# A two-layer gated attention and expert kernel: scores ahead of heads in the first layer's step, and the late values of the second layer rebuilt

### What does this kernel compute?

```python
# layer 0
x = x + tanh(g_xattn[0]) * attention0(layernorm(x), ctx, ctx)      # 16 heads of 8, biases, window wider than 64
x = x + tanh(g_ffn[0])   * moe_top2(layernorm(x))                  # 8 experts, 128 -> 512 -> 128, gelu, top 2
# layer 1
x = x + tanh(g_xattn[1]) * attention1(ctx, ctx, layernorm(x), mask)  # 16 heads of 8, key mask
x = x + tanh(g_ffn[1])   * moe_depth(layernorm(x))                 # 4 experts, 128 -> 256 -> 128, relu, 1 to 4 of them
```

### Which lines change?

- In a layer-0 step TensorE makes the scores right after the first transposes of probabilities, then turns heads, then tokens; the second turning of tokens comes after the removal of the maxima. ScalarE's order follows, and its copy of the values moves from the end of a step to the head of the next.
- The values of layer 0 are made by 4 matmuls with 128 output rows instead of 8 with 64, and go to the bank of the turned tokens (`bank7`) instead of a bank of the scores.
- VectorE takes the low part of the maxima before the third maximum, normalises the rows for the experts between the maxima of the next step, and the rows of group `k + 2` at the end of the step.
- GpSimd writes the lists at up to six points of a step.
- The late values of a group take 2 matmuls of 128x128 instead of 8 with 64 output rows; the halves of each block of two groups are copied by ScalarE (even sequences) and VectorE (odd), each in two copies. Gathers, normalisations and combinations of the first groups of layer 1 stand between them, outside the steps, and layer 1's steps begin at 0 instead of -4 on VectorE and GpSimd. The keys of its first two groups are loaded during the experts.

The diff, cut to its core:

```diff
+        def late_from(i, batch, head):
+            rows = slice(S * batch, S * batch + S)
+            return ps_s[rows, i % 4, :].rearrange("p (c j i d) -> p c j i d", c=4, j=8, i=2)[:, :, :, head, :]
+
+        def late_to(n, batch, head):
+            rows = slice(S * head, S * head + S)
+            return xn3T[rows, 2 * GT * n:2 * GT * n + 2 * GT].rearrange("p (c b j d) -> p c b j d", c=4, b=2, j=8)[:, :, batch, :, :]
+
...
-            "XT2": (xn2T_ready, 1, 1)}
+            "XT2": (xn2T_ready, 1, 1), "V": (v_ready, 1, 1)}
...
+                if g.layer == 0:
+                    found.append(("V", g.plus(1)))
...
+                if 8 <= k < 24:
+                    load_ctx(Group(0, k // 16, 1), range(2 * (k % 8), 2 * (k % 8) + 2))
...
-            def scatter_quarter(g, n):
+            def scatter_at(g, point):
 
                 rows = rows_due(g.k)
-                for k, slot, t in rows[len(rows) * n // 4:len(rows) * (n + 1) // 4]:
-                    scatter(k, slot, t)
+                spots = {2: "AD", 4: "ABCD", 6: "ABCDEF"}.get(len(rows), "")
+                if point in spots:
+                    scatter(*rows[spots.index(point)])
 
...
+                if g.layer == 0:
+                    scatter_at(g, "A")
+                elif have(4):
+                    gather(g.plus(4), 0, 0)
                 if g.layer == 1 and g.k in (GROUPS - 2, GROUPS - 1):
                     split_chunk(0, g.k - (GROUPS - 2))
                 if have(0):
                     pool.wait_ge(max_done, g.count(4, 3))
-                rows_moved(1)
                 if g.layer == 0:
-                    if have(0):
-                        pool.wait_ge(sub_done, g.count(2, 2))
-                    rows_moved(2)
+                    scatter_at(g, "B")
+                    if have(-1) and rows_due(g.k):
+                        pool.wait_ge(pv_done, g.plus(-1).count(4, 4))
+                    scatter_at(g, "C")
+                elif have(4):
+                    gather(g.plus(4), 0, 1)
                 if have(-2) or have(2):
                     inverse_deviations(g)
-                if g.layer == 1:
-                    rows_moved(2)
+                if g.layer == 1 and have(4):
+                    gather(g.plus(4), 1, 0)
                 if have(-1) and not (g.layer == 0 and g.k > LATE_SUMS):
                     rows_plus_constant(g.plus(-1))
-                rows_moved(3)
+                if g.layer == 0:
+                    scatter_at(g, "D")
+                    if len(rows_due(g.k)) == 6:
+                        pool.wait_ge(on_ready, g.plus(-1).count(1, 1))
+                    scatter_at(g, "E")
+                    scatter_at(g, "F")
+                elif have(4):
+                    gather(g.plus(4), 1, 1)
 
             nc.gpsimd.memset(mask_in, 0.0).then_inc(mask_clear, 1)
             steps(pool, 0, step)
...
+            def gather_all(g, slots=range(2)):
+                if 0 in slots:
+                    places(g)
+                for s_ in slots:
+                    for t in range(2):
+                        gather(g, s_, t)
+
+            gather_all(Group(0, 0, 1))
+            inverse_deviations(Group(0, -2, 1))
+            pool.wait_ge(v1_done, GROUPS // 2)
+            gather_all(Group(0, 1, 1))
+            gather_all(Group(0, 2, 1), (0,))
+            inverse_deviations(Group(0, -1, 1))
+            gather_all(Group(0, 2, 1), (1,))
+            gather_all(Group(0, 3, 1))
+            steps(pool, 1, step, 0)
 
...
             def values(g):
 
+                wait(act, pv_done, g.count(4, -4))
                 if g.layer == 0:
                     act.wait_ge(v_done, g.count(1, 1))
-                    v = v_bank[:, 0:GT]
                 else:
-                    act.wait_ge(v1_kept, V_ORDER.index(g.k // 2) + 1)
-                    v = xn3T[:, GT * g.k:GT * g.k + GT]
-                v = v.rearrange("p (b j d) -> p b j d", b=4, j=8)
-
-                wait(act, pv_done, g.count(4, -4))
+                    act.wait_ge(v1_odd, V_ORDER.index(g.k // 2) + 1)
                 for i in range(2):
                     r = slice(S * i, S * i + S)
-                    c = slice(DK * i, DK * i + DK)
-                    ins = copy(Vbd[g.par][r, :, :, c], v[r, :, :, :])
+                    if g.layer == 0:
+                        v = bank7[r, :].rearrange("p (b j i d) -> p b j i d", b=4, j=8, i=2)[:, :, :, i, :]
+                    else:
+                        v = xn3T[r, GT * g.k:GT * g.k + GT].rearrange("p (b j d) -> p b j d", b=4, j=8)
+                    ins = copy(Vbd[g.par][r, :, :, DK * i:DK * i + DK], v)
                 ins.then_inc(v_ready, 1)
 
             def tokens2(g):
...
                 now(probs_out, -1, 0)
-                now(tokens_in, 1)
-                now(heads_out, -2)
-                now(probs_out, -1, 1)
-                now(tokens2, -3)
-                now(probs_out, -1, 2)
-                if g.layer == 1:
+                if g.layer == 0:
                     now(values, 0)
-                now(probs_out, -1, 3)
-                now(exps, 0, 2)
-                now(exps, 0, 3)
-                if g.layer == 1:
-                    now(sums_out, -1)
-                    now(keys_queries, 1)
-                    now(exps, 0, 0)
-                else:
+                    now(heads_out, -2)
+                    now(probs_out, -1, 1)
+                    now(tokens_in, 1)
+                    if g.k >= GROUPS:
+                        now(tokens2, -3)
+                    now(probs_out, -1, 2)
+                    now(probs_out, -1, 3)
+                    now(exps, 0, 2)
+                    now(exps, 0, 3)
+                    if g.k < GROUPS:
+                        now(tokens2, -3)
                     now(exps, 0, 0)
                     now(sums_out, -1)
-                now(exps, 0, 1)
-                if g.layer == 0:
+                    now(exps, 0, 1)
                     now(keys_queries, 1)
-                    now(values, 1)
                     if g.k == -1:
                         act.wait_ge(setup_in, SETUP)
                         nc.scalar.activation(tg[:, :], gates[:, :], ACT.Tanh).then_inc(tanh_done, 1)
                 else:
+                    now(tokens_in, 1)
+                    now(heads_out, -2)
+                    now(probs_out, -1, 1)
+                    now(tokens2, -3)
+                    now(probs_out, -1, 2)
+                    now(values, 0)
+                    now(probs_out, -1, 3)
+                    now(exps, 0, 2)
+                    now(exps, 0, 3)
+                    now(sums_out, -1)
+                    now(keys_queries, 1)
+                    now(exps, 0, 0)
+                    now(exps, 0, 1)
...
-                copy(xn3T[:, 2 * GT * n:2 * GT * n + 2 * GT], ps_s[:, i % 4, :]).then_inc(v1_kept, 1)
+                copy(late_to(n, 0, 0), late_from(i, 0, 0))
+                copy(late_to(n, 0, 1), late_from(i, 0, 1)).then_inc(v1_even, 1)
...
-                    now(statistics_in, 2)
+                        route_places(block, block.k not in AT_ONCE)
                     now(maximum, 0, 2)
                     now(maximum, 0, 3)
                     now(high_maxima, 0)
+                    now(low_maxima, 0)
+                    if g.k <= GROUPS:
+                        now(normalise_mid, -3, g.plus(-1))
                     now(maximum, 0, 0)
-                    now(low_maxima, 0)
                     now(residual, -2)
                     now(maximum, 0, 1)
                     now(subtract, 0, 0)
                     now(subtract, 0, 1)
+                    now(statistics_in, 2)
...
-                    now(normalise_in, 2, g)
-                    now(normalise_mid, -2, g)
                     now(denominators, -1)
                     now(heads, -1)
+                    if block:
+                        route_read(block)
+                    now(normalise_in, 2, g)
+                    if g.k >= GROUPS:
+                        now(normalise_mid, -2, g)
...
+            def late_halves(some):
+                for i in some:
+                    n = V_ORDER[i]
+                    if n == 8:
+                        dve.wait_ge(rows_out[0], 16 * ((NT + 1) // 2))
+                        dve.wait_ge(rows_out[1], 16 * (NT // 2))
+                    dve.wait_ge(v1_done, i + 1)
+                    V.tensor_copy(late_to(n, 1, 0), late_from(i, 1, 0))
+                    V.tensor_copy(late_to(n, 1, 1), late_from(i, 1, 1)).then_inc(v1_odd, 1)
+
+            first, second, third = (Group(0, k, 1) for k in range(3))
+            late_halves(range(5))
             dve.wait_ge(folded_done, 1)
             V.tensor_copy(wq[1][:, :], bank6[:, 0:DM]).then_inc(folded_ready, 1)
+            late_halves(range(5, 9))
+            combine(first)
+            statistics_in(first)
+            moments(first, 2, lnq_st, lnq_mv, xn_ready)
+            late_halves(range(9, 14))
+            normalise_in(first, first.plus(-2))
```

(94 more changed lines are left out.)

### What did one profiled run look like?

The page is one execution under the profiler, slowest core; times in us unless marked ns, Lnnn a source line. Parts: engine busy times, 40 slices in busy tenths (PEclk is TensorE's granted clock), DMA queues, the critical chain, the costliest instruction groups (busy, mean ns, idle before and its releaser), DMA issues.

```text
span 1256.2 us, 40181 instructions
## 1 busy us (share of the span) xinstructions
PE 1078.7 (86%) x13845; PEld 895.0 (71%) x13845; DVE 921.0 (73%) x3061; ACT 755.4 (60%) x1629; POOL 543.3 (43%) x699
## 2 busy tenths in 40 slices
PE   6788878887775399999999688888888887999998
PEld 3566656665554199999999556666666666999997
DVE  4677777876667455555554279999999978988887
ACT  4788777776664065555555267777777774444443
POOL 2114455555554534444443656566666531212220
PEclk7999999999998699999999799999999999999999
DMA  6222211111110233333332311112111100000000
GB/s 189 85 78 85 68 48 50 52 42 50 49 36 27 73 94 94 96 94 94 96 93 64 79 44 48 48 43 48 48 47 44 41 7 1 26 25 17 25 17 26
DMA packets 116781, 71.89 MB, mean 57 GB/s; under 512 B 51736, under 2 KB 105240, under 8 KB 116632
## 3 DMA queue, kind: packets, MB, share of 16 engines
q1 hardware_dynamic: 108440, 53.13, 15.5%
q0 software_dynamic: 8192, 16.79, 4.5%
HBM read 45.88 MB, written 22.94 MB: 55 GB/s over the span
## 4 chain that ended last, share of the span: by engine, by line
PE 45%; DVE 26%; issue 18%; POOL 5%; SPq 4%; DMA 1%; DVEq 0%; ACT 0%; POOLq 0%; ACTq 0%
PE ps_m L1784 10%; DVE mx L1007 6%; DVE xn L955 5%; PE ps_p L1669 4%; PE ps_m L1669 4%; POOL rs L587 4%; DVE Pr L1013 3%; PE ps_s L1770 3%; PE ps_s L1501 3%; PE ps_s L1771 3%; PE ps_s L1772 3%; DVE st L942 2%; PE ps_s L1657 2%; PE ps_s L1659 2%; PE ps_s L1658 2%
## 5 line engine op out<-in xcount | busy, mean ns | idle before, releaser
L738 ACT ACTIVATE PT<-ps_p 128x512 f32<-128x512 f32 x320 | 187.5, 597 | 51.6 <-PE ps_p L1559 21.8
L1007 DVE TENSOR_REDUCE mx<-ps_s 128x8 f32<-128x512 f32 x256 | 169.1, 681 | 46.3 <-PE ps_s L1501 46.3
L822 ACT ACTIVATE Kbd<-ps_s,c 128x512 f32<-128x512 f32 x128 | 87.8, 688 | 114.8 <-PE ps_s L1659 114.5
L658 POOL DMA_INDIRECT w1a<-louts,gi x128 | 125.0, 977 | 64.2 <-DVE mx L1007 35.8
L576 POOL TENSOR_TENSOR spare<-spare 1x1 f32<-1x1 f32 x99 | 21.3, 215 | 293.6 <-DVE b1s L1362 152.2
L1544 PE MATMUL ps_p<-cst,Pr 128*128 128x128 f32 x1024 | 146.0, 276 | 0.8 <-DVE orow L1279 0.4
L1784 PE MATMUL ps_m<-xn3T 128*128 128x128 f32 x1136 | 138.0, 275 | 0.0
L1784 PEld LDWEIGHTS ps_m<-xn3T 128*128 128x128 f32 x1136 | 132.7, 192 | 0.2 <-issue 0.2
L888 ACT ACTIVATE xn3T<-ps_s,b1s 128x256 f32<-128x256 f32 x284 | 111.5, 476 | 25.8 <-PE ps_s L1772 25.8
L616 POOL DMA_INDIRECT lists<-xn3T,pos x80 | 79.0, 988 | 103.7 <-DVE mx L1007 77.9
L1544 PEld LDWEIGHTS ps_p<-cst,Pr 128*128 128x128 f32 x1024 | 119.7, 144 | 2.2 <-issue 0.9
(11 more groups left out here) (221 smaller groups left out, 2772.1 us busy)
## 6 DMA issues: line engine op xcount, KB each, us to landing
xn3T<-lists SPq DMA_DIRECT2D x71, 128.0 KB, 2.1
louts<-xn3T SPq DMA_DIRECT2D x71, 128.0 KB, 1.8
ctxg<-in_ctxT SPq DMA_DIRECT2D x32, 256.0 KB
Kbd<-in_ctxT SPq DMA_DIRECT2D x512, 8.0 KB
out<-x SPq DMA_DIRECT2D x16, 256.0 KB, 2.3
w1a<-in_L_ffn_W SPq DMA_DIRECT2D x8, 256.0 KB, 3.1
w2a<-in_L_ffn_W SPq DMA_DIRECT2D x8, 256.0 KB, 3.8
Pr<-in_ctxT SPq DMA_DIRECT2D x16, 128.0 KB, 2.4
```

The costliest lines, as they stand in the source:

```text
L658: nc.gpsimd.indirect_dma_start(ysb[g.par][:, s_, t, :], None, louts, bass.IndirectOffsetOnAxis(ap=gi[g.par][:, c:c + 1], axis=0)).then_inc ...
L738: return nc.scalar.activation(dst, src, ACT.Copy)
L1007: V.tensor_reduce(mx[g.par][:, q, :], per_key(ps_s[:, q, :]), AX, ALU.max).then_inc(max_done, 1)
```

### How long did it take before?

| | before |
|---|---|
| median of three runs | 1259.37 us (1259.32 to 1260.64) |
| profiled execution | 1257.97 us, its span 1256.2 us |
| TensorE busy with matmuls | 1078.7 us (86%) |
| VectorE busy | 921.0 us (73%) |
| ScalarE busy | 755.4 us (60%) |
| GpSimd busy | 543.3 us (43%) |
| mean granted TensorE clock, share of full speed | 0.965 |

### Faster or slower?

The edit saved 2.7% of the run time.

| | before | after |
|---|---|---|
| median time, 8 runs of each | 1260.18 us | 1224.91 us |
| lowest to highest | 1256.17 to 1262.21 | 1224.12 to 1227.07 |
| ratio, 95% interval | 1 | 0.9725 [0.9712, 0.9737] |
| profiled execution: time, span | 1257.97, 1256.2 us | 1225.3, 1223.5 us |

The change makes the kernel 2.75% faster. The median lies 3 us above the predicted 1222 us and inside the predicted range of 1204 to 1243. TensorE's granted clock averaged 0.965 of full speed in the profiled execution of before and 0.962 in that of after, so the gain doesn't come from the clock.

What follows compares the result with a forecast made beforehand. The prediction took a loop of waits, not one engine, to set the first-layer step. From 1259 us it took 26 for earlier scores and 11 for the late values, giving 1222 us, range 1204 to 1243.

Steps and rivals of the forecast that it cites:

- Scores ahead of the heads give 0.85 us a step, 26 us.: First-layer steps: TensorE's scores start when the keys are ready, before turning heads; 0.85 us in some 31 steps, 26 us.
- Spreading the list writes and moving the values to the other bank I price at nothing.: First layer: GpSimd's spread list writes and the values' move to another bank were given no gain or cost.
- The loop is itself about 10.5 us, so I don't expect all of the 2.3 us.: First-layer step: maxima, subtraction, exponentials, keys, scores take about 10.5 us, so the scores' 2.3 us is not all gained.
- The late values bring the first scores 11 us earlier.: Between experts and second layer: fewer matmuls for late values let the first scores start some 11 us earlier.
- Loading the first keys during the experts hides.: Experts' stretch: loading the second layer's first keys there hides in the queue, with no term in the sum.
- ScalarE's new order may lengthen the loop by 0.7 us, 1270 us.: First-layer steps, opposing case: values first and scores bound to earlier jobs add 0.7 us a step, 1270 us; slower 0.08.

### Why the size came out right and the reason was incomplete

**Main cause of the measured outcome.** A first-layer step is a loop of waits: scores, removal of the maxima, products, copies of the keys, scores. Letting the scores start when the keys are ready, with the values out of their bank, takes 1.8 us out of the last part of that loop (4.14 to 2.33 us in the middle of the layer). By itself the earlier place of the scores is given back: with the scores moved alone the time was 0.9996 [0.9982, 1.0009] of before. It pays in the middle steps only as other parts of the loop are kept from growing. With scores first, values moved and the late values rebuilt, but the rest of layer 0 as before, a middle step (a mean over the whole steps between 100 and 270 us) took 11.35 us, against 11.36 before; with the second turning of tokens (TensorE's transposes of the rows for the experts) moved behind the removal of the maxima as well 10.74; with GpSimd's third indirect write of a step to the experts' lists also held until the products are done 10.45, and the kernel took 1221.5 us beside 1257.0. The full change has 10.16. Over the 31 steps of the layer the full change saves the 29.2 us that the trace shows, of 32.7 in all: 23.7 in the first 24 steps and 5.5 in the last seven.

**"Scores ahead of the heads give 0.85 us a step, 26 us."** The size was nearly right: 0.94 us a step, 29.2 us. In part that is luck: the 0.85 was taken and not worked out, and the measured gain holds what the sum priced at nothing. The step that was read, 11.75 us, was also no typical one: the granted clock stood at its lower level, 0.50 of full speed, from 230 to 232 us of it, and most middle steps of before took 11.28 us. The reason was not enough. Of the whole change, putting the scores back behind the heads and the second turning of probabilities cost 12 to 14 us (0.40 us a step; 0.9835 instead of 0.9725 of before), somewhat over a third.

**"Spreading the list writes and moving the values to the other bank I price at nothing."** This step failed. In before the scores waited for ScalarE's copy of the values too, which ended at 226.92 us in the step that was read, 0.65 us after the keys (before, timeline):

```profile
226.14 0.78 ACT L738 ACTIVATE Vbd<-ps_s 64x256 f32<-64x256 f32 x2
```

With the values in their new bank, but copied in front of the scores, the kernel took 0.98 instead of 0.9725 of the time before. The time of the third list write decides 0.43 us a step (11.24 to 10.81 us over all 31 steps), where the rest of the change isn't there to make it late; with all of the change in place, letting the write go at the subtractions again lost nothing (0.9727). The middle steps of before hardly show this hold: there the write mostly began 1.28 us after the products' start, and the copy of the sums wasn't late. With the scores moved alone it began 0.4 to 1.1 us after the products' start in every middle step. But the end of layer 0 in before shows it plainly. In six of the steps from 290 to 371 us, with five to seven list writes instead of four, two writes fall into the products, whose 64 matmuls then took 3.7 to 4.0 us from the first start to the last, against 0.87 in the middle steps (before, timeline):

```profile
318.71 0.75 PE L1559 MATMUL ps_p<-PT,Vbd 128*18 128x64 f32 x40
319.06 0.96 POOL L616 DMA_INDIRECT lists<-xn3T,pos  x1 [0.30 <-issue]
...
319.94 0.31 PE L1559 MATMUL ps_p<-PT,Vbd 128*18 128x64 f32 x4 [0.47 <-issue]
320.32 0.96 POOL L616 DMA_INDIRECT lists<-xn3T,pos  x1 [0.30 <-issue]
...
322.14 0.49 PE L1559 MATMUL ps_p<-PT,Vbd 128*18 128x64 f32 x18 [1.15 <-issue]
...
322.67 0.60 ACT L738 ACTIVATE PT<-ps_p 128x512 f32<-128x512 f32 x1 [2.68 <-PE ps_p L1559]
```

The full change doesn't escape the hold either. Its second write of a step begins between 0.37 us before the products and 0.06 us after them, and in the middle steps the last of the 64 matmuls starts 1.29 to 1.71 us after the first. The later place of the second turning, worth 0.6 us of a middle step, had no term in the sum.

**"The loop is itself about 10.5 us, so I don't expect all of the 2.3 us."** This held roughly: 10.80 us over 31 steps, 10.16 in the middle. VectorE and ScalarE are busy 81% and 88% of the stretch from 200 to 250 us, so neither sets the step even now. TensorE's matmuls fill 94% of it, against 83% before; whether TensorE would set a still shorter step was not tested.

**"The late values bring the first scores 11 us earlier."** The first scores came 16.1 us earlier, counted from the start of the late values, more than predicted. But the term of the sum was the time, and that measured 3.9 us. The step that failed was to take the first scores for the end of the stretch. VectorE must combine the rows of the next groups before it takes the first maximum. GpSimd starts the second group's gathers only when all late values are done (678.22), issues four at about 1.3 us each, and the second group's combination comes at 684.57; the third group's comes at 692.12, and the maximum at 695.67, 13.3 us after the scores began. With that one wait of GpSimd taken away, the stretch was 2.4 us shorter, which confirms where the time hangs; the rest still hangs on the later gathers. The third group's last gather took 2.40 us from its issue to its landing. The Trainium skill, in "DMA: Bandwidth & Descriptors", section "Anatomy of one DMA — SWDGE (gpsimd) path", gives about 2.0 us fixed plus the bytes over 436 GB/s, by which 128 rows of 512 bytes take 2.15 us, an estimate; the trace is close to it, a little above.

**"Loading the first keys during the experts hides."** Nothing speaks against it: that stretch took 314.6 us, against 312.6 before and 309.7 to 314.6 in all kernels here.

**"ScalarE's new order may lengthen the loop by 0.7 us, 1270 us."** It didn't occur. ScalarE's copy of the values at the head of the step is the better place: put back to the end of the step it cost 0.17 us a step, 5 us in all.

**What stays open.** The two errors of the sum partly cancelled: 3 us too little for the steps, 7 too much for the late values. The new place of VectorE's two normalisations isn't needed, since the kernel with them put back took 0.9704 of before. There the second list write ends between 0.10 us before the products and 0.09 us after their start in three of four middle steps, and from products to keys' copies it took 2.71 us instead of 3.14. The low maxima were taken out only together with other parts, so their own share isn't known. Nor is it known why TensorE's products wait for the end of a write, or what the last seven steps hang on: they took 88.9 us with the full change, but 83.3 in the kernel with scores first, values moved, second turning later and the third write held.

### What carries over to other kernels?

When a loop of waits sets the period, move one job forward on paper and then ask of every part of the loop, not only of the one that you shorten, what will now stand in its way; measure the loop in parts, because a part that wins 1.4 us and a step that wins nothing tell where to look next. A wait that hardly shows in the steps that you read can still be the next one: look for it in the other steps of the same trace, for here it stood in the layer's last steps of the old kernel. And adding the pieces one by one to the old kernel found this hold, the early write, while undoing one piece in the new kernel hid it, because two parts did the same job there. For a stretch that ends with several engines' work, price the last consumer, not the first result that it could use.

### What did the runs show of the hardware?

An indirect write that GpSimd issues while TensorE's products run goes with a late end of these products, although the two share no data. With the write beginning 1.07 us after the products' first matmul, ScalarE's copy of the products began 2.47 us after it, 0.44 us after the write's end (225.56 to 226.00), with ScalarE idle for 1.06 us; with the write at 1.40 us the copy began 1.21 us after the first matmul in most steps. One change of a wait turned the one into the other.

It is TensorE that is late, not ScalarE. In the trace's record of the semaphore on which the copy waits, the products' fourth and last signal came at 225.98 in the first case, 1.36 us after the end that the trace models for the last matmul, and 0.04 us after it in the second. Where a write begins sooner, the matmuls' own starts are late: 3.7 to 4.0 us from the first to the last with two writes in their time (before, 290 to 371 us), 1.29 to 1.71 with a write from 0.37 us before to 0.06 after their start (after), and 0.87 with none. TensorE's idle time between them (0.47 and 1.15 us in the rows of before above) is put down to nothing that it waited for ("issue"). What holds it, GpSimd's work on the write or the transfer itself, isn't shown by these traces. The Trainium skill, in "SBUF — State Buffer", section "SBUF: two separate sides", says that TensorE and ScalarE have ports of their own and never wait for another engine there; by that a port would not be the cause, and no run here shows what is.
